# A pre-norm attention and mixture-of-experts layer: the next pair's first scores go ahead of its v, and other work of a slot is reordered

### What does this kernel compute?

```python
x = x + attn(layernorm(x))           # causal, one head, with its own layernorm, o_proj and residual
x = x + ffn(layernorm(x))

def attn(x):
    q, k, v = x_norm @ Wq, x_norm @ Wk, x_norm @ Wv
    p = softmax(where(causal, q @ k.T * scale, -inf))
    return p @ v @ o_proj + x
def ffn(x):
    shared = silu_and_mul(x @ gate_up.T) @ down.T * sigmoid(x @ shared_gate.T)
    w, e = top_k(softmax(x @ gate_w.T), 2)       # 8 experts, inner width 176; shared width 704
    return shared + sum_k(w_k * silu_and_mul(x @ w13[e_k].T) @ w2[e_k].T)
```

### What was edited?

In slots 0 to 2 (f < 0) and in the others, the lists of the engines are put in another order:

- `qk(next, 0)` is issued at the end of a slot, behind `pv(1)` and ahead of `v_proj`; `exps(next, 0)` goes ahead of `v_hi` on ACT; `row_max(next, 0)` and `v_lo` end the slot on DVE.
- In slots with f >= 1 and j < 2 `qk(1)` and `transpose_x` precede `transpose_y`; ACT and DVE follow.
- `last_lo` precedes the second `attended` in all slots with f >= 0, not only where j >= 2.
- In slots 0 to 2 `q_proj` goes directly behind `transpose_p(1)`, ahead of the logits, q is written to `g_banks[1]`, and `x_norm` of the next pair is done at the end of the slot before.
- `x_norm` is split into `x_norm` and `x_residual`; `x_stats` goes earlier in slots with j < 2 and f > 0; the turns at which w13 is split move.

```diff
--- before.py
+++ after.py
@@ -275,7 +275,13 @@
 
     def q_out(q):
 
-        return x_bank if q > 0 else t_banks[0]
+        if q > LATE + 1:
+            return x_bank
+        return g_banks[1] if q > 0 else t_banks[0]
+
+    def following(b, j):
+
+        return b + (j + 1) // SLOTS, (j + 1) % SLOTS
 
     def prefix_out(b, j):
 
@@ -329,7 +335,7 @@
 
 
     turns = {0: (0, 1, 2), 1: (3, 4, 5), 2: (6, 7, 8)}
-    one_split = dict(zip((3, 4, 7, 8, 11, 12, 13), range(9, N_W13)))
+    one_split = dict(zip((3, 5, 6, 7, 9, 11, 13), range(9, N_W13)))
 
     with nc.Block() as block:
 
@@ -671,7 +677,10 @@
                 q = b * SLOTS + j + 1
                 dst = q_out(q)
                 wait(pe, "xlo_done", q + 1)
-                wait(pe, "logits_read", q - 1)
+                if q > LATE + 1:
+                    wait(pe, "logits_read", q - 1)
+                else:
+                    wait(pe, "prefix_read", q - 2)
                 c = ((j + 1) % SLOTS) * 2 * P
                 for m in range(KD):
                     for k in range(KD):
@@ -683,7 +692,10 @@
             def v_proj(b, j):
 
                 q = b * SLOTS + j + 1
-                wait(pe, "qlo_done", q + 1 if q > 0 else 0)
+                if q > LATE + 1:
+                    wait(pe, "qlo_done", q + 1)
+                else:
+                    wait(pe, "logits_read", q - 1)
                 c = ((j + 1) % SLOTS) * 2 * P
                 for t in range(2):
                     for k in range(KD):
@@ -713,32 +725,41 @@
             q_proj(0, -1)
             pe.wait_ge(sem("wprod_split"), 2)
             v_proj(0, -1)
+            qk(0, 0, 0)
 
             def slot(b, j, last=False):
                 s = b * SLOTS + j
                 f = s - 1 - LATE
                 behind, behind2 = s >= 1, s >= 2
-                if not last:
-                    qk(b, j, 0)
                 if f >= 1:
                     down(f - 1, 0)
-                if f >= 0 and not last and j < 2:
+                    if j < 2 and not last:
+                        transpose_p(b, j, 0)
+                    down(f - 1, 1)
+                    prefix(b, j)
+                    if j < 2 and not last:
+                        qk(b, j, 1)
+                        transpose_x(b, j)
+                    transpose_y(b, j)
+                    if j >= 2:
+                        if s + 1 < NP:
+                            transpose_x(b, j)
+                        transpose_p(b, j, 0)
+                        qk(b, j, 1)
+                    if not last:
+                        pv(b, j, 0)
+                else:
                     transpose_p(b, j, 0)
-                if f >= 1:
-                    down(f - 1, 1)
-                if behind2:
-                    prefix(b, j)
-                if f >= 0:
-                    transpose_y(b, j)
-                if s + 1 < NP:
+                    qk(b, j, 1)
                     transpose_x(b, j)
-                if not last:
-                    if f < 0 or j >= 2:
-                        transpose_p(b, j, 0)
-                    qk(b, j, 1)
+                    if behind2:
+                        prefix(b, j)
                     pv(b, j, 0)
-                if behind and f < 0:
-                    transpose_y(b, j)
+                    if behind:
+                        transpose_y(b, j)
+                if f < 0:
+                    transpose_p(b, j, 1)
+                    q_proj(b, j)
                 if behind:
                     logits(b, j, last)
                     if f == 0:
@@ -749,11 +770,9 @@
                     transpose_logits(b, j)
                 if f >= 0:
                     unit(f, 1)
-                if not last:
-                    transpose_p(b, j, 1)
-                if f >= 0:
+                    if not last:
+                        transpose_p(b, j, 1)
                     unit(f, 2)
-                if f >= 0:
                     unit(f, 3)
                 if last:
                     prefix(B, 1)
@@ -761,15 +780,15 @@
                     pe.wait_ge(sem("pexp_done"), 2 * NP)
                     pe.matmul(s_banks[0][:, 0:NE], ones[:, :], cum[:, (NP - 1) % 2, 2, :], start=True, stop=True
                               ).then_inc(sem("count_done"), 1)
-                if s + 1 < NP:
-                    q_proj(b, j)
                 if f >= 0:
+                    if s + 1 < NP:
+                        q_proj(b, j)
                     unit(f, 4)
-                if f >= 0:
                     unit(f, 5)
                 if not last:
                     pv(b, j, 1)
                 if s + 1 < NP:
+                    qk(*following(b, j), 0)
                     v_proj(b, j)
 
             for b in range(B):
@@ -985,30 +1004,36 @@
                 s = b * SLOTS + j
                 f = s - 1 - LATE
                 behind = s >= 1
-                if f >= 0:
+                if f >= 1:
                     y_hi(b, j)
-                if not last:
-                    exps(b, j, 0)
-                if f >= 0:
                     if j < 2 and not last:
                         p_T(b, j, 0)
+                        x_gamma(b, j)
                     y_T(b, j)
-                if last:
-                    act.wait_ge(sem("pv_done"), 2 * NP)
-                if not last:
-                    if f < 0 or j >= 2:
-                        p_T(b, j, 0)
-                    if s + 1 < NP:
-                        x_gamma(b, j)
-                        x_hi(b, j)
-                    if f < 0:
-                        turn(s, 0)
-                        if behind:
-                            y_hi(b, j)
+                    if last:
+                        act.wait_ge(sem("pv_done"), 2 * NP)
+                    else:
+                        if j >= 2:
+                            p_T(b, j, 0)
+                            if s + 1 < NP:
+                                x_gamma(b, j)
+                        if s + 1 < NP:
+                            x_hi(b, j)
+                        exps(b, j, 1)
+                else:
+                    p_T(b, j, 0)
+                    if behind:
+                        y_hi(b, j)
+                    turn(s, 0)
+                    x_gamma(b, j)
+                    x_hi(b, j)
                     exps(b, j, 1)
+                    if behind:
+                        y_T(b, j)
+                if f < 0:
+                    p_T(b, j, 1)
                     turn(s, 1)
-                if behind and f < 0:
-                    y_T(b, j)
+                    q_hi(b, j)
                 if behind:
                     copy_lgT(b, j)
                 if f >= 0:
@@ -1021,7 +1046,7 @@
                 if last:
                     w2_turn(0, 1)
                 turn(s, 2)
-                if not last:
+                if f >= 0 and not last:
                     p_T(b, j, 1)
                 if f >= 0:
                     h_hi(f, 1)
@@ -1033,7 +1058,7 @@
                     unit_tanh(f, 3)
                 if last:
                     h_hi(f, 2)
-                if s + 1 < NP:
+                if f >= 0 and s + 1 < NP:
                     q_hi(b, j)
                 if f >= 0:
                     h_hi(f, 3)
@@ -1044,6 +1069,7 @@
                 if last:
                     w2_turn(1, NE)
                 if s + 1 < NP:
+                    exps(*following(b, j), 0)
                     v_hi(b, j)
                 if s in one_split:
                     split(one_split[s])
@@ -1066,6 +1092,7 @@
             wprod_hi(1)
             q_hi(0, -1)
             v_hi(0, -1)
+            exps(0, 0, 0)
             for b in range(B):
                 for j in range(SLOTS):
                     slot(b, j)
@@ -1144,13 +1171,18 @@
                 q = b * SLOTS + j + 1
                 par = (j + 1) % 2
                 wait(dve, "xpow_done", q + 1)
-                wait(dve, "x1_done", 2 * (q - 1))
                 wait(dve, "xT_tp", q)
                 for t in range(2):
                     ins = ts(nx[:, t, :], x_in[:, par, t, :], mv1[:, par, t, 0:1], r1[:, par, 1, t:t + 1],
                              ALU.subtract, ALU.mult)
                 ins.then_inc(sem("xn_done"), 1)
+
+            def x_residual(b, j):
+
+                q = b * SLOTS + j + 1
+                par = (j + 1) % 2
                 wait(dve, "xn_done", q + 1)
+                wait(dve, "x1_done", 2 * (q - 1))
                 for t in range(2):
                     ins = stt(xz[:, par, t, :], nx[:, t, :], ratio[:, par, t:t + 1], x_in[:, par, t, :],
                               ALU.mult, ALU.add)
@@ -1379,34 +1411,33 @@
                 s = b * SLOTS + j
                 f = s - 1 - LATE
                 behind, behind2 = s >= 1, s >= 2
-                v_lo(b, j - 1)
-                if f < 0:
-                    row_max(b, j, 0)
-                    x_norm(b, j)
+                if f < 1:
                     if behind:
                         y_norm(b, j)
```

(105 more changed lines are left out.)

### What did one profiled run look like?

How to read it: one execution, slowest core, us unless ns; L and a number is a source line. 1 busy time by engine, 2 the same in 40 slices (tenths; PEclk the granted TensorE clock), 3 DMA queues, 4 the chain that set the end, 5 groups by cost and what they waited for, 6 DMA issues and landing times. The chain is left out here.

```text
span 645.8 us, 14951 instructions
## 1 busy us (share of the span) xinstructions
PE 566.7 (88%) x4443; PEld 531.2 (82%) x4443; DVE 514.7 (80%) x1731; ACT 295.4 (46%) x707; POOL 307.3 (48%) x431
## 2 busy tenths in 40 slices
PE   5767699979999989999989999967999999999980
PEld 4646689879999879899888999856889999999970
DVE  4768878889787779797888987776878888888797
ACT  2452354553544545445454453433555555555420
POOL 3323343644526446344364454265355555565543
PEclk9678889999999999999998999995999999999986
DMA  5205520220210202102011012133685554553497
GB/s 181 59 30 177 180 79 2 89 67 24 67 33 34 81 9 89 48 21 66 14 53 35 17 52 69 41 105 107 171 265 148 146 159 149 147 162 128 143 386 301
DMA packets 46100, 66.74 MB, mean 103 GB/s; under 512 B 6224, under 2 KB 33360, under 8 KB 45904
## 3 DMA queue, kind: packets, MB, share of 16 engines
q1 hardware_dynamic: 39504, 47.97, 24.6%
q0 software_dynamic: 6528, 17.90, 7.6%
HBM read 36.40 MB, written 30.50 MB: 104 GB/s over the span
## 5 line engine op out<-in xcount | busy, mean ns | idle before, releaser
L235 PE MATMUL bank<-yT,wG 128*128 128x256 f32 x924 | 122.8, 286 | 7.0 <-DVE h L1347 6.5
L235 PEld LDWEIGHTS bank<-yT,wG 128*128 128x128 f32 x924 | 114.2, 191 | 10.4 <-issue 9.7
L1842 POOL DMA_INDIRECT exp_tab<-eo,rows x72 | 71.1, 987 | 30.2 <-issue 26.2
L235 PE MATMUL probsT<-wE,rT 128*128 x432 | 81.1, 323 | 0.0
L1736 POOL DMA_INDIRECT row_tab<-y,di x64 | 62.9, 983 | 17.6 <-issue 17.6
L1722 POOL TENSOR_TENSOR hT<-h,hT 128x256 fp32r<-128x256 f32 x68 | 50.3, 745 | 38.2 <-ACT hT L972 37.7
L235 PEld LDWEIGHTS probsT<-wE,rT 128*128 128x128 f32 x432 | 68.2, 188 | 0.1
L235 PE MATMUL probsT<-wS,hT 128*128 128x256 f32 x420 | 59.1, 295 | 9.6 <-issue 6.9
L235 PEld LDWEIGHTS probsT<-wS,hT 128*128 128x128 f32 x420 | 54.7, 199 | 10.8 <-issue 10.7
L972 ACT ACTIVATE hT<-h 128x256 fp32r<-128x256 f32 x84 | 35.0, 417 | 61.7 <-DVE h L1347 61.6
L1700 POOL TENSOR_TENSOR xT<-xg,xT 128x512 fp32r<-128x512 f32 x16 | 21.3, 1331 | 88.1 <-ACT xT L939 88.1
(11 more groups left out here) (215 smaller groups left out, 1245.2 us busy)
## 6 DMA issues: line engine op xcount, KB each, us to landing
rows<-row_tab SPq DMA_DIRECT2D x72, 129.0 KB, 2.3
cx<-exp_tab SPq DMA_DIRECT2D x32, 256.0 KB, 5.5
x_in<-x SPq DMA_DIRECT2D x16, 256.0 KB, 3.4
xs_tab<-x SPq DMA_DIRECT2D x16, 256.0 KB, 2.2
acc<-xs_tab SPq DMA_DIRECT2D x16, 256.0 KB
out<-acc SPq DMA_DIRECT2D x16, 256.0 KB, 4.0
stage<-w SPq DMA_DIRECT2D x8, 352.0 KB, 3.1
stage<-wgu SPq DMA_DIRECT2D x4, 352.0 KB, 5.5
```

The lines of the kernel that those rows point to most:

```text
L235: ins = pe.matmul(dst, lhs(a), rhs(b), start=first and n == 0, stop=last and n == 2)
L1842: pool.indirect_dma_start(out=exp_tab, out_offset=bass.IndirectOffsetOnAxis(ap=rows[:, u, :].bitcast(i32)[:, D:D + 1], axis=0), in_=eo[:, ...
```

### How fast was the old version?

| | |
|---|---|
| time, median of 3 runs | 646.62 us (646.24 to 649.14) |
| the profiled execution, its own time | 647.53 us |
| its span | 645.8 us |
| mean granted TensorE clock | 0.954 |
| PE busy | 566.7 us (88%) |
| DVE busy | 514.7 us (80%) |
| ACT busy | 295.4 us (46%) |
| POOL busy | 307.3 us (48%) |
| HBM traffic over the span | 104 GB/s |

### Faster or slower?

Change in run time: +1.4%.

The changed kernel takes 657.32 us (median of 4 runs, 654.77 to 657.73) against 647.62 us for the one before on the same chip: a ratio of 1.014, with a 95% interval of 1.0114 to 1.0165. It is slower by about 10 us, outside the range, on the side that the forecast gave 8 in 100. The experiments further down are set against 647.28 us, the median of all 24 runs of the kernel before.

The account below looks back on a forecast made before the run. TensorE was taken to set the pace in the slots, with only its waits able to change: 646.6 - 4.5 - 4 - 8 + 3 = 633.1 us. It predicted 633 us, 8 times in 10 between 623 and 643.

Parts of the forecast that it names:

- TensorE sets the pace, and only its waits can change: In the slots: TensorE's matmuls stay the same, so only its waits at fixed places can be won or lost.
- 4.5 us for p in the later slots: Later slots: with v in between, TensorE's wait for ACT's p nearly vanishes; 4.9 us at stake, 4.5 counted.
- 4 us in front of the down product: Ahead of the down product: 6.9 us of waits, read as for h's last low half; 4 us should go.
- 8 us in the first slots: First slots: x's norm made a slot ahead (5.7 us gone), q fills other waits, DVE soon limits; 8 us.
- I allow 3 us of new waits: DVE and ACT: v's low half behind exponent and row maximum, y's norm behind it; 3 us of loss.
- The way to the slower side: Long slots: DVE awaits exponents before v's low half, 1.5 us in 13 slots; 657.6 us; slower chance 0.08.

### Why was the prediction wrong?

The main cause of the slower time is one place in VectorE's list. In the later slots the norm of y was left behind v's low half, and that now has to wait until ScalarE has done the next slot's exponents. With y's norm alone moved ahead of v's low half the kernel took 644.85 us instead of 657.32 (647.28 before). That one step gives back 12.5 us, more than the change had lost. Slots with j of 0 and 1 are called short here and those with j of 2 and 3 long, y is what the second norm hands to the router and the shared expert, and p the exponents of the scores; the first slots are 0 to 2.

- **TensorE sets the pace, and only its waits can change: right in the main, but not complete.** From TensorE's transposes of slot 3's router logits to those of the last pair's it was 334.4 us and is now 349.9, 15.5 more. Its idle time there went from 20.7 to 29.7 us, which is 8.9 of it. The other 6.6 are the same matmuls taking longer, 320.2 us instead of 313.7: TensorE's granted clock fell to 1.2 GHz four times on this way, against once before. With y's norm alone moved it did not fall there, and the matmuls took 313.6 us. Ahead of this stretch the changed kernel was 3.6 us shorter and behind it 2.1, so that the span grew by 9.8 us.
- **4.5 us for p in the later slots: half of it came.** These waits went from 5.0 to 2.8 us. Those in slots with j = 0 are gone, and 0.95 us is left in each slot with j = 1.
- **4 us in front of the down product: right, and more.** These unnamed waits went from 6.9 to 1.3 us, and with the later slots put back they were 6.8 again. The prediction took them for waits for the last low half of h on VectorE, and the trace bears it out: in a slot with j = 1 that step ended at 234.78 us and the down product began at 234.88. It ended 1.99 us behind the last h, and 0.90 us in the changed kernel, where it precedes the second normalisation. No run moved it by itself.
- **8 us in the first slots: mis-sized, it was 3.3 us, and the waits only changed places.** With the first slots' part alone the kernel took 643.94 us. Of TensorE's waits from 13 to 104 us those for x's norm are gone (5.7 us), as are those for y (6.0) and most for its transposed copy (4.2 to 1.1), but those for p went from 3.1 to 16.0 us: the list adds up to 22.3 us in both kernels. The scores are issued earlier and their row maximum is not: in slot 2 they end at about 46.8 us, and VectorE, which has router and statistics first, reaches the maximum at 50.78. What made the first slots shorter in the profile is TensorE's busy time up to the transposes of slot 3's logits, 63.9 to 60.6 us at a granted clock of 0.85 and 0.90; with the first slots' part alone it was 63.4 us at 0.89, and the idle time 27.5 us against 28.3 before. The prediction said that VectorE would soon be the limit, and counted too much all the same.
- **"I allow 3 us of new waits", for v's low half behind the exponents and y's norm behind it: the step that failed.** The new waits in the later slots were 10.0 us for y, in the six long slots (1.5 to 1.8 us each, with 0.8 as before at the end), 5.6 us for x's norm in the six short ones, and 4.9 us more for y's transposed copy (1.1 to 6.0). With only the long slots begun in the old order on ScalarE and VectorE the kernel took 650.34 us, which gives back 7.0 us. Moving y's norm gave back 5.5 us more, as it reaches the short slots too: there x's norm stands behind y's, and its waits fell to 0.3 us when y's norm went ahead.
- **The way to the slower side was named, and given too small a chance.** It said that VectorE would sit in front of v's low half until ScalarE had done the exponents, with y 1.5 us late, and gave 657.6 us. The mechanism agrees with the runs, and its size per slot came out as 1.5 to 1.8 us, but in six slots and not in 13, with short slots adding theirs through x's norm; slower matmuls, which it did not have, added 6.6 us, and the first slots did gain. That its sum meets the measured 657.32 us is therefore luck. The rows that decide it were there: VectorE's order at the end of a slot, and y's norm 0.98 us behind the statistics with its transposes just in time.

With y's norm in the right place the whole change is worth 2.4 us (647.28 - 644.85), no more than its first slots alone (3.3 us; the intervals overlap): in the later slots the waits that it removes come back as waits for y's transposed copy, 6.0 us instead of 1.1, and for h, 5.7 instead of 3.6.

### What carries over to other kernels?

When a step is moved ahead on an in-order engine, look at what stands behind the wait that it brings along, not only at what it feeds: an independent step behind it comes late by the whole wait. Find the idle time that the new order makes on the helper engines (here 1.44 us in front of v's low half) and put there what others wait for. A list that was just in time for several consumers has no slack to give: count the time from its last common input to each of them before and after.

### What did the hardware show beside this?

A small step of VectorE stretched while GpSimd worked on SBUF data. In all six later short slots the x statistics' last step but one, a step on 2 values per partition, took 0.95 us (0.96 in one), where it took 0.17 in the kernel before; the timelines of VectorE and GpSimd in the changed kernel:

```profile
215.84 0.95 DVE L1164 TENSOR_SCALAR b<-mv 128x2 f32<-128x2 f32 x1
```

```profile
215.60 1.16 POOL L1754 TENSOR_TENSOR y<-ny,y 128x512 f16<-128x512 f32 x1 [2.70 <-ACT y L907]
```

It ends when GpSimd's low half of y does, at 216.8 us. The Trainium skill's page "SBUF — State Buffer", section "Who interferes with whom", says that VectorE and GpSimd share a port pair that one of them holds for a whole instruction. These rows agree with it; no run here took the overlap away by itself. Over the whole run VectorE was busy for 526.0 us against 514.7, with the same 1731 instructions; how much of that comes from steps that now meet in this way was not measured.

TensorE's clock fell within the slots. A short slot of the changed kernel on TensorE, and the granted clock of that stretch (PEclk, the third number from the end; 0.5 is 1.2 GHz, 1.0 is 2.4):

```profile
220.49 0.61 PE L615 MATMUL bank<-yT,wR 128*20 128x256 f32 x2 [1.17 <-ACT yT L917]
...
221.33 2.73 PE L235 MATMUL bank<-yT,wG 128*128 128x256 f32 x12
```

```profile
216.00:224.00 8.00, 5.64 (x38) 5.07 (x38) 7.76 (x23) 3.27 (x7) 3.56 (x4) 0.79 0.10 33
```

The twelve matmuls of the shared expert's first unit took 2.73 us here and 1.56 us in the next slot of its kind, at 331.35 us. In the kernel before, the second scores of a slot with j = 3 took 2.99 us, and 4.38 us in the fall at 300 us of the changed one. The four falls (near 111, 220, 299 and 436 us) came behind waits of 1.1 to 1.8 us; the kernel with y's norm ahead showed none between 100 and 430 us. That the waits cause them was not tested by itself, and a wait is not enough: the same wait for y's transposed copy, 1.17 us at 330.87 us, was followed by no fall. The two steps named lost 1.2 and 1.4 us to a fall. Over the way from slot 3's router to the last one TensorE was busy for 320.2 and 320.0 us in the kernels with four falls there (the changed one, and the one with x's statistics put back), and for 313.6 to 315.9 us in the others, which had two at most.
